# Feed-forward gating: the softmax sum is applied at the reads of the products, and the gates multiply in one GpSimd pass

### What is the reference?

```python
x = x + attn_a(layernorm(x));  x = x + ffn(layernorm(x))
x = x + attn_b(layernorm(x));  x = x + ffn(layernorm(x))     # x: 32 x 256 x 128, f32

def ffn(x):
    score_out = softmax(gated_bottleneck(x, so_...))          # 128 scores for each token
    s_v_out, s_i_out = top_k(score_out, 32)
    full = x @ weight
    out_branch = full at s_i_out, times s_v_out, 0 elsewhere
    score_in = softmax(gated_bottleneck(x, si_...))
    s_v_in, s_i_in = top_k(score_in, 32)
    x_sparse = x at s_i_in, times s_v_in, 0 elsewhere
    in_branch = x_sparse @ weight
    return out_branch + in_branch + bias
```

### What does the change do?

1/Z no longer multiplies the gates. It is applied by ScalarE, as the scale of the read of the full product, and where the gated product is read: by VectorE in the pass with attention, by ScalarE in the last pass. The scaled product and the normed x lie side by side in one tile, and one GpSimd instruction of 512 columns multiplies it by the gates. The full product is computed two steps after its logits' step rather than in it, and the load of a ring slot waits for the GpSimd product.

```diff
 ORDER_F = [
-    ("xnT", 3, 0), ("read_xnT", 3, 0), ("probs", 4, 0), ("logits", 0, 0), ("left", 2, 0), ("top", 1, 0),
-    ("main", 3, 0), ("read_main", 3, 0), ("probsT", 4, 0), ("read_logits", 0, 0), ("read_probsT", 4, 0),
-    ("rot", 3, 0), ("full", 0, 0), ("gates", 2, 0), ("read_rot", 3, 0), ("all", 1, 0), ("read_full", 0, 0),
+    ("xnT", 3, 0), ("read_xnT", 3, 0), ("probs", 4, 0), ("logits", 0, 0), ("left", 2, 0), ("gates", 2, 0), ("top", 1, 0),
+    ("full", 2, 0), ("main", 3, 0), ("read_main", 3, 0), ("read_full", 2, 0), ("prod", 2, 0), ("probsT", 4, 0),
+    ("read_logits", 0, 0), ("read_probsT", 4, 0), ("rot", 3, 0), ("read_rot", 3, 0), ("all", 1, 0),
     ("cos", 3, 0), ("xgT", 2, 0), ("read_xgT", 2, 0), ("xb", 2, 0), ("top", 1, 1), ("pv", 4, 0), ("read_pv", 4, 0),
...
 ORDER_LAST = [
-    ("logits", 0, 0), ("left", 2, 0), ("read_logits", 0, 0), ("full", 0, 0), ("read_full", 0, 0), ("top", 1, 0),
-    ("all", 1, 0), ("top", 1, 1), ("gates", 2, 0), ("xgT", 2, 0), ("read_xgT", 2, 0), ("xb", 2, 0), ("top", 1, 2),
-    ("o", 2, 0), ("top", 1, 3), ("load", -1, 0), ("read_o", 2, 0), ("add", 2, 0), ("store", 2, 0),
+    ("logits", 0, 0), ("left", 2, 0), ("gates", 2, 0), ("full", 2, 0), ("read_logits", 0, 0), ("read_full", 2, 0),
+    ("prod", 2, 0), ("top", 1, 0), ("all", 1, 0), ("top", 1, 1), ("xgT", 2, 0), ("read_xgT", 2, 0), ("xb", 2, 0),
+    ("top", 1, 2), ("o", 2, 0), ("top", 1, 3), ("load", -1, 0), ("read_o", 2, 0), ("add", 2, 0), ("store", 2, 0),
 ]
...
                         elif what == "xgT":
-                            pe.wait_ge(gated_ok, NGATE * (b + 1))
+                            pe.wait_ge(prod_ok, b + 1)
...
                         elif what == "read_full":
                             act.wait_ge(full_ps, turn["full"](s, source) + 1)
-                            nc.scalar.copy(full_s[:, v].rearrange("p a b -> p (a b)"), full_bank).then_inc(full_read, 1)
+                            act.wait_ge(z_ok, b + 1)
+                            for qt in range(QT):
+                                e = nc.scalar.activation(pair_f[:, v, qt, 0, :], full_bank[:, qt * D:(qt + 1) * D], ACT.Copy,
+                                                         scale=z_inv[:, v, 2 * qt:2 * qt + 1])
+                            e.then_inc(full_read, 1)
...
                         elif what == "read_o" and not with_attention:
...
-                            nc.scalar.copy(o_raw[:].rearrange("p a b -> p (a b)"), gate_bank).then_inc(gate_read, 1)
+                            for qt in range(QT):
+                                e = nc.scalar.activation(o_raw[:, qt, :], gate_bank[:, qt * D:(qt + 1) * D], ACT.Copy,
+                                                         scale=z_inv[:, v, 2 * qt + 1:2 * qt + 2])
+                            e.then_inc(gate_read, 1)
...
                         elif what == "gates":
-                            dve.wait_ge(exps_ok, b + 1)
-                            nc.vector.reciprocal(z_inv[:], z[:, v]).then_inc(z_ok, 1)
-                            dve.wait_ge(z_ok, b + 1)
-                            dve.wait_ge(gates_ok, b + 1)
-                            for qt in range(QT):
-                                for i, (dst, other) in enumerate(((gated, full_s), (xg, xn_f))):
-                                    g = 2 * qt + i
-                                    nc.vector.scalar_tensor_tensor(out=dst[:, qt, :], in0=row(gates, g),
-                                                                   scalar=z_inv[:, g:g + 1], in1=other[:, v, qt, :],
-                                                                   op0=ALU.mult, op1=ALU.mult).then_inc(gated_ok, 1)
+                            dve.wait_ge(sums_ok, b + 1)
+                            nc.vector.reciprocal(z_inv[:, v], z[:, v]).then_inc(z_ok, 1)
                         elif what == "read_o" and with_attention:
...
-                            nc.vector.tensor_tensor(m.x[:, bass.ds(b * QT, QT), :],
-                                                    gate_bank.rearrange("p (a b) -> p a b", a=QT), xb[:],
-                                                    ALU.add).then_inc(gate_read, 1)
+                            for qt in range(QT):
+                                e = nc.vector.scalar_tensor_tensor(out=m.x[:, b * QT + qt, :], in0=gate_bank[:, qt * D:(qt + 1) * D],
+                                                                   scalar=z_inv[:, v, 2 * qt + 1:2 * qt + 2], in1=xb[:, qt, :],
+                                                                   op0=ALU.mult, op1=ALU.add)
+                            e.then_inc(gate_read, 1)
...
+                        elif what == "prod":
+                            pool.wait_ge(full_read, turn["full"](s, "full") + 1)
+                            need(pool, gate_read, turn["gate"](s, "xgT"))
+                            pool.wait_ge(gates_ok, b + 1)
+                            nc.gpsimd.tensor_tensor(prod[:].rearrange("p a b c -> p (a b c)"),
+                                                    gates[:].rearrange("p a b -> p (a b)"),
+                                                    pair_f[:, v].rearrange("p a b c -> p (a b c)"), ALU.mult).then_inc(prod_ok, 1)
...
-                    settle(sp, m, gated_ok, NGATE * (b - 2))
+                    settle(sp, m, prod_ok, b - 2)
```

More of the change, by code:

```diff
@@ L721, in sem @@
             return ctx.enter_context(nc.semaphore(f"f{n}_{name}"))
-        xn_f = sb("xn_f", [P, RING, QT, D])
+        pair_f = sb("pair_f", [P, RING, QT, 2, D])
         xnT_f = sb("xnT_f", [P, RING, SEQ])
@@ L732, in feed_forward @@
         z = sb("z", [P, RING, NGATE])
-        z_inv = sb("z_inv", [P, NGATE])
+        z_inv = sb("z_inv", [P, RING, NGATE])
         gates = sb("gates", [P, QT, 2 * D])
-        full_s = sb("full_s", [P, RING, QT, D])
-        gated = sb("gated", [P, QT, D])
-        xg = sb("xg", [P, QT, D])
+        prod = sb("prod", [P, QT, 2, D])
         xgT = sb("xgT", [P, SEQ])
@@ L754, in feed_forward @@
         gates_ok = sem("gates_ok")
-        gated_ok = sem("gated_ok")
+        prod_ok = sem("prod_ok")
+        sums_ok = sem("sums_ok")
         xb_ok = sem("xb_ok")
@@ L818, in step @@
                             need(pe, full_read, turn["full"](s, what))
+                            pe.wait_ge(loaded, 48 * (b + 1))
                             for qt in range(QT):
@@ L823, in step @@
                         elif what == "xgT":
-                            pe.wait_ge(gated_ok, NGATE * (b + 1))
+                            pe.wait_ge(prod_ok, b + 1)
                             need(pe, gate_read, turn["gate"](s, what))
                             for qt in range(QT):
-                                mm = nc.tensor.transpose(gate_bank[:, qt * P:(qt + 1) * P], xg[:, qt, :], m.ident[:])
+                                mm = nc.tensor.transpose(gate_bank[:, qt * P:(qt + 1) * P], prod[:, qt, 1, :], m.ident[:])
                             mm.then_inc(gate_ps, 1)
@@ L906, in step @@
                             for g in range(NGATE):
-                                nc.scalar.activation(row(e_all, g), row(logit[:, v], g), ACT.Exp,
-                                                     bias=neg_top[:, v, g:g + 1], accum_out=z[:, v, g:g + 1])
+                                e = nc.scalar.activation(row(e_all, g), row(logit[:, v], g), ACT.Exp,
+                                                         bias=neg_top[:, v, g:g + 1], accum_out=z[:, v, g:g + 1])
+                            e.then_inc(sums_ok, 1)
                         elif what == "left":
@@ L1044, in step @@
                             pool.wait_ge(exps_ok, b + 1)
-                            need(pool, gated_ok, NGATE * b)
                             nc.gpsimd.tensor_tensor(gates[:], e_all[:], e_left[:], ALU.subtract).then_inc(gates_ok, 1)
@@ L1050, in step @@
                                                     ALU.add).then_inc(xb_ok, 1)
+                        elif what == "prod":
[5 more added lines that the diff above has]
+                                                    pair_f[:, v].rearrange("p a b c -> p (a b c)"), ALU.mult).then_inc(prod_ok, 1)
                         elif what == "xb":
-                            pool.wait_ge(gated_ok, NGATE * (b + 1))
                             pool.wait_ge(xb_ok, 2 * b + 1)
-                            nc.gpsimd.tensor_tensor(xb[:], xb[:], gated[:], ALU.add).then_inc(xb_ok, 1)
+                            pool.wait_ge(prod_ok, b + 1)
+                            nc.gpsimd.tensor_tensor(xb[:], xb[:], prod[:, :, 0, :], ALU.add).then_inc(xb_ok, 1)
                         elif what == "all":
@@ L1098, in load @@
                     settle(sp, m, loaded, 48 * b)
-                    settle(sp, m, gated_ok, NGATE * (b - 2))
+                    settle(sp, m, prod_ok, b - 2)
                     sp.dma_start(xa[0:NL, v, :], m.gate_in[:, bass.ds(b * SEQ, SEQ)]).then_inc(loaded, 16)
```

(2 more changed lines are left out.)

### Where does the old version spend its time?

The page is one execution under the profiler, slowest core; times in us unless marked ns, Lnnn a source line. Parts: engine busy times, 40 slices in busy tenths (PEclk is TensorE's granted clock), DMA queues, the critical chain, the costliest instruction groups (busy, mean ns, idle before and its releaser), DMA issues. The chain is left out here.

```text
span 1740.8 us, 34514 instructions
## 1 busy us (share of the span) xinstructions
PE 1325.6 (76%) x7488; PEld 862.3 (50%) x7488; DVE 1233.7 (71%) x5063; ACT 893.3 (51%) x2285; POOL 777.6 (45%) x1455
## 2 busy tenths in 40 slices
PE   2899999999999999999956766666776663555554
PEld 1455555555555555555524544544555542444442
DVE  4656666666666666665517888888888945999998
ACT  0245455455454454454445666666666645555554
POOL 4444344344344344343104666666666651444444
PEclk9999999999999999999976888888888875555555
DMA  5332232232232231232101111111111101111111
GB/s 156 94 79 58 71 84 55 72 84 55 72 84 53 74 84 51 75 84 57 36 27 35 38 38 39 37 38 36 41 34 41 34 19 40 54 54 56 55 53 34
DMA packets 140975, 99.38 MB, mean 57 GB/s; under 512 B 14719, under 2 KB 135488, under 8 KB 140864
## 3 DMA queue, kind: packets, MB, share of 16 engines
q1 hardware_dynamic: 140882, 98.45, 20.4%
HBM read 48.06 MB, written 46.14 MB: 54 GB/s over the span
## 5 line engine op out<-in xcount | busy, mean ns | idle before, releaser
L500 DVE TENSOR_REDUCE nmax<-s_bank 128x2 f32<-128x512 f32 x512 | 335.1, 687 | 287.4 <-PE s_bank L387 287.0
L458 ACT ACTIVATE probs<-st_bank 128x512 f32<-128x512 f32 x512 | 278.3, 598 | 268.7 <-PE st_bank L361 263.7
L376 PE MATMUL pv_bank<-probs,v_aug 128*32 128x256 f32 x2048 | 359.8, 382 | 0.0
L376 PEld LDWEIGHTS pv_bank<-probs,v_aug 128*32 128x32 f32 x2048 | 170.1, 109 | 154.0 <-issue 25.6
L990 DVE MATCH_REPLACE8 f_left<-f_top,f_left 128x128 f32<-128x128 f32 x768 | 204.0, 282 | 0.0
L387 PE MATMUL s_bank<-k_stack,q_stack 96*128 96x256 bf16 x1024 | 182.1, 279 | 10.5 <-DMA k_stack<-stack_hbm 4.6
L986 DVE MAX8 f_top<-f_left 128x8 f32<-128x128 f32 x768 | 166.7, 282 | 0.3
L814 PE MATMUL f_logit_bank<-w_gate,f_xa 65*128 65x256 f32 x256 | 122.3, 630 | 57.6 <-DMA f_xn_f<-xn_hbm 57.6
L361 PE MATMUL st_bank<-q_stack,k_stack 102*128 102x256 bf16 x1024 | 159.9, 273 | 2.5 <-ACT probs L458 1.2
L586 POOL TENSOR_TENSOR qkT<-rope_terms 128x256 f32<-128x256 f32 x64 | 46.4, 725 | 241.9 <-DVE rope_terms L247 241.9
L1046 POOL TENSOR_TENSOR f_gates<-f_e_all,f_e_left 128x512 f32<-128x512 f32 x64 | 81.3, 1270 | 159.1 <-ACT f_e_left L912 156.1
(11 more groups left out here) (118 smaller groups left out, 2671.2 us busy)
## 6 DMA issues: line engine op xcount, KB each, us to landing
stack_hbm<-parts SPq DMA_DIRECT2D x128, 96.0 KB, 2.2
q_stack<-stack_hbm SPq DMA_DIRECT2D x64, 192.0 KB, 3.0
k_stack<-stack_hbm SPq DMA_DIRECT2D x64, 192.0 KB, 3.4
stack_hbm<-parts SPq DMA_DIRECT2D x128, 64.0 KB, 2.1
xn_hbm<-xn SPq DMA_DIRECT2D x64, 128.0 KB, 2.1
xnT_hbm<-xnT SPq DMA_DIRECT2D x64, 128.0 KB, 2.3
f_xnT_f<-xnT_hbm SPq DMA_DIRECT2D x64, 128.0 KB, 2.1
f_xn_f<-xn_hbm SPq DMA_DIRECT2D x64, 128.0 KB, 2.1
```

The source lines that it names most:

```text
L376: mm = nc.tensor.matmul(pv_bank[VW * j:VW * (j + 1), pair // 4, :], v_aug[:, v, kt, pair].rearrange("p a b -> p (a b)")[:, VW * par:VW * ( ...
L458: nc.scalar.activation(probs[:, k % 4, par].rearrange("p b c -> p (b c)"), st_bank[:, (h + v) % RING].rearrange("p b c -> p (b c)"), ACT.E ...
L500: nc.vector.tensor_reduce(nmax[:, k // 8, :, k // 2 % 4, k % 2], s_bank[:, k % 2], AX.X, ALU.max, negate=True).then_inc(max_ok, 1)
```

### How long did it take before?

| | before |
|---|---|
| median of 3 runs | 1745.55 us |
| span of the profiled execution | 1740.8 us |
| TensorE busy | 1325.6 us (76%) |
| VectorE busy | 1233.7 us (71%) |
| ScalarE busy | 893.3 us (51%) |
| GpSimd busy | 777.6 us (45%) |
| window 950 to 1400 us (pass with attention): VectorE, ScalarE, GpSimd busy | 379.59, 285.26, 294.52 us |
| window 1420 to 1740 us (last pass): VectorE, ScalarE, GpSimd busy | 278.39, 166.69, 123.81 us |

### What was expected?

The prediction took a loop of ScalarE and GpSimd, not VectorE, to bound each step. Last pass +9 us, pass with attention +28 and -4, sum +33, reduced for part of the GpSimd wait to +26: 1772 us, range 1736 to 1802.

### Faster or slower?

The edit cost 3.0% of the run time.

The kernel became slower: 1796.63 us (1794.5 to 1797.95) against 1745.03, a ratio of 1.0297 with an interval of 1.0282 to 1.0312, or 51.6 us. The profiled execution took 1794.5 us, of which its span is 1791.3.

The account below looks back on a forecast made before the run.

Parts of the forecast that it names:

- VectorE's saved time would hardly count: Both feed-forward passes: VectorE loses four multiplies a batch, but this hardly counts; slower by over 0.2% had chance 0.73.
- a loop of their own: Both feed-forward passes, 32 steps each: ScalarE and GpSimd close a loop around each step, which the change lengthens.
- +1.3 us in some 22 steps: Pass with attention: GpSimd's longer queue and the product's wait for the scaled read add 1.3 us a step, +28.
- 0.3 for GpSimd's queue: Pass with attention: GpSimd's waits for VectorE (0.57 and 0.42 us) go, the product's 1.27 comes: +0.3 us.
- 1.0 for the wait for the read: Pass with attention: the product waits for the scaled read, queued on ScalarE behind another read: 1.0 us more, estimated.
- 0.4 in the steps at a loop trip's start: Pass with attention: VectorE is late in these steps, so about 0.4 us comes back in each: -4 us.
- +9 us in a loop of exponentials, gates, product, maxima, transposes, second product and read: Last pass: 7.77 - 0.54 + 1.27 + 0.27 = 8.8 us a step against 8.51, about +9 us in 32 steps.
- the read of the gated product, split in two: Last pass: the split read adds about 0.27 us a step, estimated from 1.28 us of four exponentials against 0.37.
- the wait for VectorE's product that went away: Last pass: 0.54 us of each step, a wait for transposes of a VectorE product, is taken off the sum.
- The way to the other side: Last pass has more slack, VectorE's 1.1 us a step comes through: 1710 to 1735 us; faster by over 0.2%: chance 0.2.

### Why was the prediction right in its sign, and the loss twice the forecast?

**The main cause.** The new GpSimd product waited in each step of the pass with attention for the scaled read of the full product, which ScalarE made only after the read of the main projection. With that read alone put first, the kernel took 1761.73 us, 34.9 of the 51.6 us back. Most of the rest was lost in the last pass, where the product released the loads of the next batch and the logits waited for all of them: with the logits' load no longer released by the product, and the logits waiting for that load alone, 13.3 us came back. With both edits, the kernel took 1745.36 us, a ratio to the kernel before of 1.0008 (0.9998 to 1.0017).

**That VectorE's saved time would hardly count: right.** The forecast said that ScalarE and GpSimd close a loop of their own, which the change lengthens. VectorE was busy for 92 us less, and in the pass with attention alone it waited 98.3 us for TensorE's attention product, which stands behind the transposes of the new product. Where the gain went is shown by the product itself: in the kernel with both edits, cutting it from 512 to 128 columns made each product 0.82 us shorter and the kernel 52.8 us faster, about 0.82 for each of the 64. The product lies on the path of both passes. The forecast passed over one thing: in the last pass VectorE itself set the step before the change. From 1500 to 1660 us it was busy for 159.33 of 160 us, and in one step ScalarE waited 0.74 us for it and 0.54 us for transposes of its product. The new product of 1.27 us used up these waits: freed of the loads, the loop of ScalarE and GpSimd closes in 8.47 us, and the step before was 8.52.

**The pass with attention: mechanism right, size too small.** The forecast was +1.3 us in some 22 steps, out of 0.3 for GpSimd's queue and 1.0 for the wait for the read, less 0.4 in the steps at a loop trip's start: 24 us. The pass became 40 us longer. The wait was 0.95 us where the forecast had 1.0, and the stretch from gates to norm in an ordinary step grew from 7.78 to 8.95 us, +1.17. What was missing in the sum is mainly the other half of the step: from norm to the next gates the average grew from 7.68 to 8.14 us. There TensorE ran its transposes at a granted clock of 0.50 instead of 1.00, after about the same pause (1.62 and 1.69 us), and the convolution's matmuls took 547 ns instead of 385; in the two steps shown, transposes and convolution together took 0.72 us longer. Why the clock fell is not shown. When the read was put first, the clock there was 0.99, the matmuls took 395 ns, and the stretch was 7.70 us again. That the clock rather than some other wait makes up all of the 0.46 us was not tested alone. The Trainium skill, in "TensorE: Matmul & The Clock Gate", Part 1, gives the array two levels, 2.4 GHz and 1.2 GHz, by how busy it has been recently; the granted 1.00 and 0.50 of these windows are those two. Two terms of the sum can be read by themselves. With the read first, the stretch from gates to norm took 7.97 us against 7.72 in an ordinary step before, which bears out the 0.3 for GpSimd's queue. The 0.4 us that was to come back at a trip's start did not: that step went from 16.95 to 17.19 us, and with both edits, without VectorE's standstill there, it took 15.97.

**The last pass: right size, wrong loop.** The forecast was +9 us in a loop of exponentials, gates, product, maxima, transposes, second product and read, at 8.8 us a step. The pass became 13 us longer, at 9.02 a step, but the loads held it, which the forecast left out altogether: that the size came out near is luck. The loop that it named closes in 8.47 us, as the kernel with only the logits' load set free shows; before, the step was 8.52. It was over-sized by 0.3, and two of its terms make 0.2 of that: the read of the gated product, split in two, costs 0.14 us rather than 0.27 before the next exponentials can follow, and the wait for VectorE's product that went away was 0.63 rather than 0.54 once it is read from the end of one step's exponentials to the next copy.

**The way to the other side.** The forecast let VectorE's 1.1 us a step come through in the last pass, should the loop have slack. Before the change it had some, ScalarE's waits for VectorE; with the product in it nothing was left: the loop takes 8.47 us by itself, against 7.7 for VectorE's work and 8.52 for the step before.

### What carries over to other kernels?

Before work is moved from a busy engine to an idle one, follow the step round through every queue, the loads too: an engine that is 45% busy can still be the path, because its instructions wait for others in the order of the list. When an instruction is added to such a queue, price its own length, the wait for the slowest of its inputs in the queue of whichever engine makes it, and what it releases. A step with several loops of nearly the same length gives back little when one of its engines is relieved: in the last pass VectorE's 8.52 us became 7.7, but the new work made two other loops of 8.47 and 9.02 us.

### What did the runs show of the hardware?

- VectorE stood still at the start of loop trips in some programs only. Before the change it did so once a trip in the pass with attention, for 24.7 us in seven trips; for four of them (13.6 us) the profile shows nothing that it waits for, and three (11.1 us) it puts down to ScalarE's copy of the logits. After the change there is no such stall (1.4 us in all); with the product on VectorE in that pass it was back, 25.8 us in seven trips. One of the two instruction queues of the page carried 72 packets before, 36 after, and 71 with the product on VectorE. This would fit code of VectorE that is loaded again in each trip, but no run tested it, and what decides it is open.
- VectorE's multiplies of two tiles were held up by GpSimd. Before the change such a multiply took 0.34 us, but 1.36 us (from 1191.21) beside a GpSimd rotation of 1.33 us (from 1191.09), and both ended within 0.2 us. The Trainium skill, in "SBUF — State Buffer", section "Who interferes with whom", says that a VectorE instruction with two SBUF inputs contends with a GpSimd instruction that reads SBUF, and that the ports they share are locked exclusively; this trace agrees. With the whole product of 512 columns on VectorE it took 1.20 us on average; how much of that is waiting was not measured.
- The load of the normed x into a tile in which it alternates with the product was cut into more pieces: 149,131 DMA packets instead of 140,975, the difference being about 64 loads of 128 rows, and 2.5 us from issue to landing (the median) instead of 2.1. In the last pass this landing is a part of the loop of loads.
